# Masked cross-attention: maxima and inverted sums travel through DRAM instead of PE, and the subtraction runs six steps behind its group

## The chip, the cores and the metric

The kernel runs on one core of a Trainium2 chip. Its engines are PE (matrix products and transposes, into PSUM), DVE (elementwise work and reductions), ACT (activation functions and copies), POOL (elementwise work on SBUF) and SP (issues transfers). Each runs its own program in order and meets the others in semaphores. The metric is the time of one execution on the device in microseconds; less is better.

## The reference

The model refines 8 x 64 rows of width 256 in four layers of cross-attention, self-attention and a feed-forward part, everything in float32. The change touches the cross-attentions of layers L1 and L3, which are the same function with other widths of the keys' heads:

```python
q = (text_hidden @ Wq).reshape(B, T_text, N_HEADS, HEAD_DIM).transpose(0, 2, 1, 3)
k = (vision_tokens @ Wk).reshape(B, T_vis, N_KV_HEADS, HEAD_DIM).transpose(0, 2, 1, 3)
...
scores = jnp.einsum('bhtd,bhsd->bhts', q, k) / scale
scores = jnp.where(mask, scores, -jnp.inf)
attn = jax.nn.softmax(scores, axis=-1)
attn = jnp.nan_to_num(attn, nan=0.0)
out = jnp.einsum('bhts,bhsd->bhtd', attn, v)
...
x = x + _L1_xattn_ref(_layernorm(x, axis=-1), ctx_1024, mask_BxS2_bf1, L1_xattn_Wq, ...)
```

There are 8 batch elements, 64 queries, 16 heads and 1601 context tokens of width 128.

## The kernel before

The kernel is one program of stages, one after the other. In the masked cross-attentions `head_queries` folds the key weights into the queries, `context_columns` (kind "mask") does the attention over the raw context, and `heads_out` applies the value and output weights. The change lies in `context_columns`.

A *group* is one batch element and one half of the heads: 8 heads x 64 queries = 512 columns. There are 16 groups (NG). The context is cut into 13 tiles of up to 128 tokens (NT), so the loop has 208 steps (NI). Every engine runs the same loop over steps i, and does in step i what is due there: the score product of tile i, and the later parts of older tiles, by fixed distances.

- PE multiplies the tile of context with the queries into one of three PSUM banks (line 512). ACT copies the scores from there into the ring `probs` of 20 tiles in SBUF (line 648), and DVE takes the running maximum over the tiles of a group into `top` (lines 731 and 733).
- At the group's end PE turns `top` in four 128x128 transposes (line 544), DVE reduces it to `most`, [128, 4] (line 755): the maximum of column 128 b + c lies in partition c, element b. PE then spreads it over all partitions by four transposes of a broadcast column, into a PSUM bank (line 553).
- SUB = NT + 3 steps after the score product DVE subtracts that bank from the tile in `probs` (line 710), a step later ACT takes the exponential (line 629), and another step later PE multiplies with the context's rows (line 529) while POOL adds the tile to the sums `acc` (lines 807 and 810).
- When a group is through, PE turns `acc` (line 562), DVE reduces, clamps and inverts it to `rest`, [128, 4] (lines 760, 763 and 773), PE spreads it (line 573), and DVE multiplies the group's result in `M.QT` by it (line 785, the division).
- SP loads the keys and rows of the context, 800 and 832 KB for a batch element, two ahead.

The order on each engine is written out by the loop; `due(i, late)` says which group has its turn in step i.

Of the kernel before, what the change touches and what calls it, by code (L numbers as in the profile page):

```python
# [8 lines left out]
ALU = mybir.AluOpType  # L9
ACT = mybir.ActivationFunctionType  # L10
AX = mybir.AxisListType
F32 = mybir.dt.float32
# [3 lines left out]
P = 128  # L16
BATCH, SEQ, DIM = 8, 64, 256
# [334 lines left out]
def context_columns(nc, M, A, kind, scale, W, source):  # L352

    norm, dca = kind == "rms", kind == "dca"
    U, HG = 2, 8
    N = HG * SEQ
    main = CTX - 16 if dca else CTX
    tiles = [(lo, min(main, lo + P)) for lo in range(0, main, P)]
    NT = len(tiles)
    SPAN = U * NT  # L360
    NG = U * BATCH
    NI = NG * NT
    SUB, EXP, VAL = NT + 3, NT + 4, NT + 5
    RING, BANKS, KEYS = 20, 3, 3 if norm else 2
    V_BANKS, M_BANKS = ((3, 7), (5, 6)) if kind == "mask" else ((3,), (5,))
    T_BANK, X_BANK = 4, 6
    HALF = 2 * BANK
    LEAD = {"mask": 0, "rms": SPAN + 4, "dca": SPAN}[kind]
# [3 lines left out]
    with ExitStack() as ctx:  # L372
        def sb(name, shape, dt=F32):
            return ctx.enter_context(nc.sbuf_tensor(unique(name), shape, dt))
        ctxT = source.keysT
        probs, top, acc = sb("probs", [P, RING, N]), sb("top", [P, 2, N]), sb("acc", [P, 2, N])
        most, rest = sb("most", [P, 2, 4]), sb("rest", [P, 2, 4])
        if not dca:
            rows = source.rows
        if kind == "mask":  # L380
            hidden8, hidden = source.hidden8, sb("hidden", [P, BATCH, NT])
        if norm:
            wk, ksq = source.wk, sb("ksq", [P, 2, HALF])
            rk, var, aid = (sb(n, [P, 3, NT, HEADS]) for n in ("rk", "key_var", "key_aid"))
# [7 lines left out]
        with stage(nc, "ready", "scored", "by_act",  # L392
                   "by_dve", "maxed", "top_turned", "most_ready", "most_spread", "shifted", "exped", "valued", "summed",
                   "value_kept", "sum_turned", "sum_ready", "sum_clamped", "rest_ready", "rest_spread", "divided", "folded",
                   "projected", "squared", "reduced", "var_ready", "root_ready", "step", "scaled", "vals_kept", "keys_biased",
                   "keys_scaled", "keys_turned", "keys_kept") as (block, S):
            keys_in, rows_in = source.keys_in, source.rows_in
            flat = M.psum[:, :, :].rearrange("p a b -> p (a b)")
            STEPS = range(-LEAD, NI + VAL + 6)

            def at(i):

# [39 lines left out]

            @block.sync
            def _(sp):
                for s in range(2, BATCH):
                    if s >= KEYS:
                        if dca:
                            sp.wait_ge(S["projected"], NT * (s - KEYS + 1))
                        else:
                            sp.wait_ge(S["scored"], SPAN * (s - KEYS + 1))  # L450
                        source.load_keys(s)
                    if not dca:
                        sp.wait_ge(S["valued"], SPAN * (s - 1))
                        source.load_rows(s)

            @block.tensor
            def _(pe):
# [38 lines left out]
                for i in STEPS:  # L496
                    if i == 0 and norm:
                        pe.wait_ge(S["squared"], LEAD)
                    if 0 <= i < NI:
                        g, s, t, lo, hi, m = at(i)  # L500
# [37 lines left out]
                    g = due(i, NT)  # L538
                    if g is not None:
                        pe.wait_ge(S["maxed"], NT * (g + 1))  # L540
                        if g >= 2:
                            pe.wait_ge(S["divided"], g - 1)
                        for b in range(4):
                            last = nc.tensor.transpose(M.bank[T_BANK][:, b * P:(b + 1) * P], top[:, g % 2, b * P:(b + 1) * P],
                                                       M.ident[:, :])
                        last.then_inc(S["top_turned"], 1)
                    g = due(i, NT + 2)
                    if g is not None:
                        pe.wait_ge(S["most_ready"], g + 1)
                        if g >= len(M_BANKS):  # L550
                            pe.wait_ge(S["shifted"], NT * (g + 1 - len(M_BANKS)))
                        for b in range(4):
                            last = nc.tensor.transpose(M.bank[M_BANKS[g % len(M_BANKS)]][:, b * P:(b + 1) * P],  # L553
                                                       most[:, g % 2, b:b + 1].broadcast_to([P, P]), M.ident[:, :])
                        last.then_inc(S["most_spread"], 1)
# [7 lines left out]
                                                       M.ident[:, :])  # L563
                        last.then_inc(S["sum_turned"], 1)
                    g = due(i, NT + VAL + 3)
                    if g is not None:
                        pe.wait_ge(S["rest_ready"], g + 1)
                        for b in range(4):
                            if dca:
                                last = nc.tensor.matmul(M.bank[T_BANK][32 * b:32 * b + 32, 0:P], apart[:, g % 2, b, :],  # L570
                                                        M.ident[:, :], start=True, stop=True)
                            else:
                                last = nc.tensor.transpose(M.bank[T_BANK][:, b * P:(b + 1) * P],
                                                           rest[:, g % 2, b:b + 1].broadcast_to([P, P]), M.ident[:, :])
                        last.then_inc(S["rest_spread"], 1)
# [83 lines left out]
            def _(dve):  # L659
# [43 lines left out]
                for i in STEPS:  # L703
                    if 0 <= i - SUB < NI:
                        g, s, t, lo, hi, m = at(i - SUB)
                        x = probs[0:m, (i - SUB) % RING, :]
                        wait_kept(dve, i - SUB)
                        if t == 0:
                            dve.wait_ge(S["most_spread"], g + 1)
                        nc.vector.tensor_tensor(x, x, M.bank[M_BANKS[g % len(M_BANKS)]][0:m, :], ALU.subtract).then_inc(S["shifted"], 1)  # L710
# [41 lines left out]
                    g = due(i, NT + 1)  # L752
                    if g is not None:
                        dve.wait_ge(S["top_turned"], g + 1)
                        nc.vector.tensor_reduce(most[:, g % 2, :], turned, AX.X, ALU.max).then_inc(S["most_ready"], 1)
                    g = due(i, NT + VAL + 1)
                    if g is not None:
                        z = rest[:, g % 2, :]
                        dve.wait_ge(S["sum_turned"], g + 1)
                        nc.vector.tensor_reduce(z, turned, AX.X, ALU.add).then_inc(S["sum_ready"], 1)  # L760
                        if kind == "mask":
                            dve.wait_ge(S["sum_ready"], g + 1)
                            nc.vector.tensor_scalar(z, z, 1e-30, None, ALU.max).then_inc(S["sum_clamped"], 1)
                            dve.wait_ge(S["sum_clamped"], g + 1)
                        else:
                            dve.wait_ge(S["sum_ready"], g + 1)
                        if dca:
                            step(nc.vector.reciprocal(z, z))
                            nc.vector.tensor_tensor(apart[:, g % 2, :, :], z.unsqueeze(2).broadcast_to([P, 4, 32]),
                                                    pair[:, :].unsqueeze(1).broadcast_to([P, 4, 32]),  # L770
                                                    ALU.mult).then_inc(S["rest_ready"], 1)
                        else:
                            nc.vector.reciprocal(z, z).then_inc(S["rest_ready"], 1)
                    g = due(i, NT + VAL + 4)
                    if g is not None:
                        dve.wait_ge(S["rest_spread"], g + 1)
                        dve.wait_ge(S["value_kept"], g + 1)
                        if dca:
# [2132 lines left out]
```

## Time and profile before

| what | time |
|---|---|
| three runs | 3456.58 us median (3451.17 to 3458.02) |
| the profiled execution | 3450.75 us, span 3449.0 us |
| first masked stage, first score product to first product of the next stage | 1304.88 to 1704.13 us |
| second masked stage, the same | 2783.34 to 3182.56 us |

The span is the time from the first to the last instruction of the profiled execution. The rows below come from its page and trace. A timeline row gives start, duration, engine, line of the kernel, operation, what it writes and reads, and how many instructions it merges; in brackets stands the idle time ahead of it and what ended that. PE's products of 512 columns count two instructions each, because a float32 product is issued in two halves.

### The profile page before, as it was taken

Reading aid. Unit: us, or ns where it says so; the run is one execution under the profiler, and the core shown is the slowest. Engines: PE = TensorE matmul, PEld = TensorE weight load, DVE = VectorE, ACT = ScalarE, POOL = GpSimd, SP = SyncE. Lnnn points to the kernel's source line nnn. Section 1 sums busy time; section 2 is a strip of 40 time slices with the busy share of each in tenths; the row PEclk is TensorE's granted clock in tenths of the full one; section 3 lists DMA queues with packets and bytes.
Section 4 is the critical chain, followed back from the end, with each engine's and each line's share of the span. In section 5 each row is a group of like instructions: output and inputs, shape, how many; then the busy total and the mean of one; then the engine's idle time right before and its main releaser. Section 6 shows DMA issues by size and latency. Waiting matters only on the chain. (4 is left out here: it accounts for less than half of the span.)

```text
span 3449.0 us, 34408 instructions
## 1 busy us (share of the span) xinstructions
PE 2934.5 (85%) x10305; PEld 1458.9 (42%) x10306; DVE 2316.0 (67%) x3735; ACT 1689.9 (49%) x3381; POOL 1176.4 (34%) x992
## 2 busy tenths in 40 slices
PE   7999999998898989999942267888876699999897
PEld 3344444443555654444431132333334444444564
DVE  4688888889166537888567647777776368886143
ACT  2556665565243226666420236666652156665243
POOL 0023333336100004666533004655571036666002
PEclk9999999999899999999976579999987899999998
DMA  2100000000150011010010100000001211100401
GB/s 107 37 0 20 20 20 20 20 11 1 51 141 1 1 70 50 30 39 30 1 63 12 39 10 20 11 10 11 1 1 44 83 40 39 39 30 1 113 1 44
DMA packets 73481, 110.48 MB, mean 32 GB/s; under 512 B 15792, under 2 KB 61776, under 8 KB 71888
## 3 DMA queue, kind: packets, MB, share of 16 engines
q1 hardware_dynamic: 73296, 108.29, 9.7%
q8 instruction: 83, 1.36, 0.2%
q14 instruction: 102, 0.84, 0.1%
HBM read 107.23 MB, written 1.05 MB: 31 GB/s over the span
## 5 line engine op out<-in xcount | busy, mean ns | idle before, releaser
L810 POOL TENSOR_TENSOR acc<-acc,probs 128x512 f32<-128x512 f32 (+2 forms) x768 | 982.8, 1280 | 764.1 <-ACT probs L629 731.3
L529 PE MATMUL psum<-probs,ctx_rows 128*128 128x512 f32 (+1 forms) x1248 | 633.7, 594 | 17.4 <-ACT probs L629 7.7
L512 PE MATMUL psum<-QT,ctxT 128*128 128x512 f32 (+1 forms) x1248 | 634.1, 594 | 4.5 <-ACT ksq L583 2.7
L710 DVE TENSOR_TENSOR probs<-probs,psum 128x512 f32<-128x512 f32 (+2 forms) x832 | 558.3, 675 | 7.2 <-PE psum L553 7.0
L648 ACT COPY probs<-psum 128x512 f32<-128x512 f32 (+2 forms) x624 | 362.9, 582 | 204.6 <-PE psum L512 201.1
L466 PE MATMUL psum<-wk_sb,ctxT 128*128 128x512 f32 (+1 forms) x832 | 389.6, 596 | 10.5 <-ACT ksq L583 9.3
L529 PEld LDWEIGHTS psum<-probs,ctx_rows 128*128 128x128 f32 (+1 forms) x1248 | 233.8, 190 | 320.9 <-issue 283.6
L733 DVE SCALAR_TENSOR_TENSOR top<-psum,hidden,top 128x512 f32<-128x512 f32 (+1 forms) x384 | 287.5, 749 | 121.7 <-ACT probs L648 118.8
L583 ACT ACTIVATE ksq<-psum 128x1024 f32<-128x1024 f32 (+1 forms) x208 | 212.7, 1023 | 284.9 <-PE psum L466 277.3
L629 ACT ACTIVATE probs<-probs,hidden 128x512 f32<-128x512 f32 (+1 forms) x416 | 299.0, 723 | 56.7 <-DVE probs L710 54.7
L807 POOL COPY acc<-probs 128x512 f32<-128x512 f32 x64 | 39.2, 613 | 840.6 <-ACT probs L629 840.6
L512 PEld LDWEIGHTS psum<-QT,ctxT 128*128 128x128 f32 (+1 forms) x1248 | 216.7, 186 | 226.0 <-issue 206.8
L629 ACT ACTIVATE probs<-probs 128x512 f32<-128x512 f32 (+2 forms) x416 | 259.8, 627 | 57.6 <-DVE probs L710 57.0
L664 DVE TENSOR_REDUCE key_var<-ksq 128x8 f32<-128x1024 f32 (+1 forms) x208 | 251.7, 1211 | 16.2 <-ACT ksq L583 16.2
L466 PEld LDWEIGHTS psum<-wk_sb,ctxT 128*128 128x128 f32 (+1 forms) x832 | 153.0, 186 | 221.5 <-issue 164.1
L512 PE MATMUL psum<-QT,keysT 128*128 128x512 f32 (+1 forms) x416 | 230.9, 639 | 1.2 <-ACT keysT L607 1.2
L737 DVE TENSOR_TENSOR top<-probs,top 128x512 f32<-128x512 f32 x192 | 145.0, 755 | 94.0 <-ACT probs L644 89.5
L737 DVE TENSOR_TENSOR top<-psum,top 128x512 f32<-128x512 f32 x192 | 132.2, 688 | 105.1 <-ACT probs L648 104.6
L795 POOL TENSOR_TENSOR kn<-kn,rk 128x256 f32<-128x256 f32 (+1 forms) x104 | 62.7, 625 | 266.4 <-DVE rk L694 266.4
L480 PE MATMUL psum<-wkv,ctxT 128*128 128x512 f32 (+1 forms) x208 | 115.7, 643 | 5.6 <-ACT vals L592 3.7
L644 ACT ACTIVATE probs<-psum,rk 128x64 f32<-128x64 f32 x512 | 111.4, 335 | 0.8 <-PE psum L512 0.8
L525 PEld LDWEIGHTS psum<-probs,vals 128*32 128x32 f32 (+1 forms) x1664 | 34.0, 111 | 182.2 <-issue 82.9
(440 smaller groups left out, 3910.7 us busy)
## 6 DMA issues: line engine op xcount, KB each, us to landing
ctx_rows<-in_ctx_rows SPq DMA_DIRECT2D x24, 832.0 KB, 4.5
ctxT<-in_ctx_T SPq DMA_DIRECT2D x24, 800.5 KB, 5.2
ctxT<-in_ctx_T SPq DMA_DIRECT2D x8, 792.5 KB, 4.4
wq_sb<-in_L_xattn_Wq SPq DMA_DIRECT2D x3, 2048.0 KB, 7.5
wo_sb<-in_L_xattn_Wo SPq DMA_DIRECT2D x3, 2048.0 KB, 9.4
wd<-in_L_ffn_wd SPq DMA_DIRECT2D x1, 3072.0 KB, 11.7
w_q<-in_L_attn_w_aq SPq DMA_DIRECT2D x8, 256.0 KB, 3.1
w_o<-in_L_attn_w_ao SPq DMA_DIRECT2D x1, 2048.0 KB, 10.3
```

The lines of the kernel that those rows point to most:

```text
L466: last = nc.tensor.matmul(M.bank[bank + j][0:hi - lo, :], ctxT[:, s % KEYS, lo:hi], wk[:, half * HALF + j * BANK:half * HALF + (j + 1) * B ...
L480: nc.tensor.matmul(M.bank[X_BANK + t % 2][0:hi - lo, :], ctxT[:, s % KEYS, lo:hi], wkv[:, :], start=True, stop=True).then_inc(S["projected ...
L512: nc.tensor.matmul(M.bank[i % BANKS][0:m, :], key, M.QT[:, s, HG * (g % U):HG * (g % U + 1), :], start=True, stop=True).then_inc(S["scored ...
L529: last = nc.tensor.matmul(M.bank[V_BANKS[g % len(V_BANKS)]], rows[0:m, s % 2, t, :], probs[0:m, j % RING, :], start=t == 0, stop=t == NT - 1)
L583: nc.scalar.square(ksq[0:hi - lo, v % 2, :], flat[0:hi - lo, bank * BANK:bank * BANK + HALF]).then_inc(S["squared"], 1)
L629: nc.scalar.activation(x, x, ACT.Exp, bias=bias, scale=scale).then_inc(S["exped"], 1)
L648: nc.scalar.copy(probs[0:m, i % RING, :], M.bank[i % BANKS][0:m, :]).then_inc(S["by_act"], 1)
L664: nc.vector.tensor_reduce(var[0:hi - lo, s % SLOTS, t, HG * half:HG * (half + 1)], ksq[0:hi - lo, v % 2, :].rearrange("p (h d) -> p h d", ...
L710: nc.vector.tensor_tensor(x, x, M.bank[M_BANKS[g % len(M_BANKS)]][0:m, :], ALU.subtract).then_inc(S["shifted"], 1)
L733: last = nc.vector.scalar_tensor_tensor(x, bank, hidden[0:m, s, t:t + 1], x, ALU.add, ALU.max)
L737: last = nc.vector.tensor_tensor(x, kept if norm else bank, x, ALU.max)
L810: nc.gpsimd.tensor_tensor(a, a, x, ALU.add).then_inc(S["summed"], 1)
```

## The change

In the masked loops the two small tiles `most` and `rest` are no longer spread by PE. SP stores each one to a small array in DRAM and, when it has landed, loads it back with a broadcast, so that all 512 values stand in each partition of a new SBUF tile (`maxima`, `inverse`). They stand there in the order in which they were stored, c before b, and DVE reads them with a step of four elements. The distance SUB grows from NT + 3 to NT + 6, and EXP, VAL and all that follows move with it; the division comes six instead of four steps after VAL. The ring has 24 tiles instead of 20. The other two kinds keep their code.

```diff
-    SUB, EXP, VAL = NT + 3, NT + 4, NT + 5
-    RING, BANKS, KEYS = 20, 3, 3 if norm else 2
+    SUB = NT + (6 if kind == "mask" else 3)
+    EXP, VAL = SUB + 1, SUB + 2
+    RING, BANKS, KEYS = 24 if kind == "mask" else 20, 3, 3 if norm else 2
...
+            inverse, beside = sb("inverse", [P, 2, N]), A["inverses"]
+            maxima, aside = sb("maxima", [P, 2, N]), A["maxima"]
...
+                def spread_most(g):
+                    if not 0 <= g < NG:
+                        return
+                    sp.wait_ge(S["most_ready"], g + 1)
+                    if g >= 2:
+                        sp.wait_ge(S["shifted"], NT * (g - 1))
+                    sp.dma_start(aside[g % 2], most[:, g % 2, :]).then_inc(S["most_stored"], 16)
+                    sp.wait_ge(S["most_stored"], 16 * (g + 1))
+                    sp.dma_start(maxima[:, g % 2, :], aside[g % 2].rearrange("p b -> (p b)").unsqueeze(0).broadcast_to([P, N])).then_inc(S["most_spread"], 16)
...
+                masked = kind == "mask"
+                if masked:
+                    spread_most(0)
+                for s in range(2, BATCH + 3 if masked else BATCH):
+                    if masked:
+                        spread_rest(U * s - 5)
+                    if KEYS <= s < BATCH:
...
                         source.load_keys(s)
-                    if not dca:
+                    if masked:
+                        spread_most(U * s - 3)
+                        spread_rest(U * s - 4)
+                        spread_most(U * s - 2)
+                    if not dca and s < BATCH:
                         sp.wait_ge(S["valued"], SPAN * (s - 1))
                         source.load_rows(s)
...
                         if g >= 2:
-                            pe.wait_ge(S["divided"], g - 1)
+                            pe.wait_ge(S["sum_ready"] if kind == "mask" else S["divided"], g - 1)
...
                     g = due(i, NT + 2)
-                    if g is not None:
+                    if g is not None and kind != "mask":
...
                     g = due(i, NT + VAL + 3)
-                    if g is not None:
+                    if g is not None and kind != "mask":
...
+                        if kind == "mask":
+                            if t == 0:
+                                dve.wait_ge(S["most_spread"], 16 * (g + 1))
+                            x = x.rearrange("p (b c) -> p b c", b=4)
+                            nc.vector.tensor_tensor(x, x, maxima[0:m, g % 2, :].rearrange("p (c b) -> p b c", b=4), ALU.subtract).then_inc(S["shifted"], 1)
...
+                        if g >= 2 and kind == "mask":
+                            dve.wait_ge(S["most_stored"], 16 * (g - 1))
...
-                    g = due(i, NT + VAL + 4)
+                    g = due(i, NT + VAL + DIVIDE)
                     if g is not None:
-                        dve.wait_ge(S["rest_spread"], g + 1)
+                        if kind == "mask":
+                            dve.wait_ge(S["rest_loaded"], 16 * (g + 1))
...
+                        if kind == "mask":
+                            x = M.QT[:, g // U, HG * (g % U):HG * (g % U + 1), :].rearrange("p (b e) q -> p b e q", e=2)
+                            nc.vector.tensor_tensor(x, x, inverse[:, g % 2, :].rearrange("p (e q b) -> p b e q", b=4, e=2),
+                                                    ALU.mult).then_inc(S["divided"], 1)
```

`spread_rest` is the same as `spread_most` for `rest`, `beside` and `inverse`; it waits for `rest_ready` and, two groups back, for `divided`. In the changed kernel the subtraction is line 745, POOL's addition keeps its code.

On DVE, at the start of the first masked loop (`top` is the running maximum, `most` its reduction, `probs` the ring of tiles), there stands before:

```order
L731 TENSOR_SCALAR top<-psum,hidden 128x512
L733 SCALAR_TENSOR_TENSOR top<-psum,hidden,top 128x512
L755 TENSOR_REDUCE most<-psum 128x4
L733 SCALAR_TENSOR_TENSOR top<-psum,hidden,top 128x512
L710 TENSOR_TENSOR probs<-probs,psum 128x512
```

and in the changed kernel:

```order
L770 TENSOR_SCALAR top<-psum,hidden 128x512
L772 SCALAR_TENSOR_TENSOR top<-psum,hidden,top 128x512
L796 TENSOR_REDUCE most<-psum 128x4
L772 SCALAR_TENSOR_TENSOR top<-psum,hidden,top 128x512 x4
L745 TENSOR_TENSOR probs<-probs,maxima 128x512
```

Three more maxima stand ahead of the first subtraction, and its second operand is the SBUF tile `maxima` instead of a PSUM bank.

On PE, in the middle of the first masked loop, a group has these rows before, from the turning of `top` to the spreading of `rest` (L512 is a score product, L529 a value product):

```order
L544 MATMUL psum<-ident,top 128x128 x4
L512 MATMUL psum<-QT,ctxT 128x512
L529 MATMUL psum<-probs,ctx_rows 128x512
L512 MATMUL psum<-QT,ctxT 128x512
L529 MATMUL psum<-probs,ctx_rows 128x512
L553 MATMUL psum<-ident,most 128x128 x4
L512 MATMUL psum<-QT,ctxT 128x512
...
L562 MATMUL psum<-ident,acc 128x128 x4
...
L573 MATMUL psum<-ident,rest 128x128 x4
```

and in the changed kernel, from the turning of `top` on:

```order
L577 MATMUL psum<-ident,top 128x128 x4
L545 MATMUL psum<-QT,ctxT 128x512
L562 MATMUL psum<-probs,ctx_rows 128x512
L545 MATMUL psum<-QT,ctxT 128x512
L562 MATMUL psum<-probs,ctx_rows 128x512
L545 MATMUL psum<-QT,ctxT 128x512
L562 MATMUL psum<-probs,ctx_rows 128x512
```

The blocks of `most` and `rest` are gone from PE; those of `top` and `acc` stay.

## Rows read from the trace of the kernel before

**Rows 1.** Table of windows, masked loop: us, busy time by engine, PEclk, DMA, GB/s

```profile
1500.00:1550.00 50.00, 50.00 (x145) 23.77 (x144) 41.31 (x65) 34.48 (x58) 33.37 (x28) 1.00 0.10 34
```

**Rows 2.** Timeline of PE, first masked loop, one group

```profile
1499.99 0.60 PE L573 MATMUL psum<-ident,rest 128*128 128x128 f32 x4
1500.43 1.02 PE L512 MATMUL psum<-QT,ctxT 128*128 128x512 f32 x2
...
1524.07 0.60 PE L573 MATMUL psum<-ident,rest 128*128 128x128 f32 x4
```

**Rows 3.** Timeline of DVE and POOL, first masked loop, the same group

```profile
1503.38 0.68 DVE L710 TENSOR_TENSOR probs<-probs,psum 128x512 f32<-128x512 f32 x1
1503.97 0.74 DVE L733 SCALAR_TENSOR_TENSOR top<-psum,hidden,top 128x512 f32<-128x512 f32 x1
...
1507.92 1.27 POOL L810 TENSOR_TENSOR acc<-acc,probs 128x512 f32<-128x512 f32 x1 [0.34 <-ACT probs L629]
...
1511.80 0.68 DVE L755 TENSOR_REDUCE most<-psum 128x4 f32<-128x512 f32 x1
...
1515.66 0.61 POOL L807 COPY acc<-probs 128x512 f32<-128x512 f32 x1 [0.49 <-ACT probs L629]
...
1521.98 0.57 DVE L763 TENSOR_SCALAR rest<-rest 128x4 f32<-128x4 f32 x1
1522.59 0.18 DVE L773 RECIPROCAL rest<-rest 128x4 f32<-128x4 f32 x1
```

**Rows 4.** Timeline of DVE and POOL in the first cross-attention, outside the masked loops

```profile
472.23 1.26 POOL L810 TENSOR_TENSOR acc<-acc,probs 128x512 f32<-128x512 f32 x1 [2.17 <-ACT probs L629]
472.70 1.34 DVE L737 TENSOR_TENSOR top<-probs,top 128x512 f32<-128x512 f32 x1
...
827.24 1.28 POOL L810 TENSOR_TENSOR acc<-acc,probs 128x512 f32<-128x512 f32 x1 [0.44 <-ACT probs L629]
827.28 0.68 DVE L710 TENSOR_TENSOR probs<-probs,psum 128x512 f32<-128x512 f32 x1
...
828.59 0.69 DVE L737 TENSOR_TENSOR top<-probs,top 65x512 f32<-65x512 f32 x1
828.70 1.71 POOL L810 TENSOR_TENSOR acc<-acc,probs 128x512 f32<-128x512 f32 x1 [0.19 <-ACT probs L629]
```

**Rows 5.** Groups of ACT by line and form: busy us, mean ns, idle before

```profile
L648 ACT COPY probs<-psum 128x512 f32<-128x512 f32 x576 | 335.1, 582 | 188.8 <-PE psum L512 185.3
L592 ACT COPY vals<-psum 128x256 f32<-128x256 f32 x96 | 35.8, 372 | 110.7 <-DVE kn L673 96.1 <-PE psum L480 14.6
L1574 ACT COPY vT<-psum 128x256 f32<-128x256 f32 x4 | 2.4, 598 | 1.1 <-PE psum L1562 1.1
```

**Rows 6.** Timeline at the start of the first masked stage

```profile
1304.88 12.45 PE L512 MATMUL psum<-QT,ctxT 128*128 128x512 f32 x28 [0.93 <-PEq L56]
...
1320.77 0.68 DVE L755 TENSOR_REDUCE most<-psum 128x4 f32<-128x512 f32 x1
```

**Rows 7.** Timeline at the end of the first masked stage

```profile
1682.79 16.81 POOL L810 TENSOR_TENSOR acc<-acc,probs 128x512 f32<-128x512 f32 x12
...
1699.65 1.12 PE L562 MATMUL psum<-ident,acc 128*128 128x128 f32 x4 [5.98 <-POOL acc L810]
...
1701.53 0.17 DVE L763 TENSOR_SCALAR rest<-rest 128x4 f32<-128x4 f32 x1
...
1701.97 1.12 PE L573 MATMUL psum<-ident,rest 128*128 128x128 f32 x4 [1.20 <-DVE rest L773]
...
1704.13 3.75 PE L830 MATMUL psum<-QT,wv_sb 128*128 128x512 f32 x4 [1.04 <-PEq L56]
```

**Rows 8.** Transfers by tile: queue, count, KB each, us from issue to landing

```profile
ctxT<-in_ctx_T SPq DMA_DIRECT2D x24, 800.5 KB, 5.2
...
scratch<-O SPq DMA_DIRECT2D x8, 64.0 KB, 2.6
...
br<-in_L_ffn_br SPq DMA_DIRECT2D x1, 4.0 KB, 2.4
```

More of the change, by code:

```diff
@@ L391, in context_columns @@
         SLOTS = 3 if norm else 1
-        with stage(nc, "ready", "scored", "by_act",
+        with stage(nc, "ready", "scored", "rest_stored", "rest_loaded", "most_stored", "by_act",
                    "by_dve", "maxed", "top_turned", "most_ready", "most_spread", "shifted", "exped", "valued", "summed",
@@ L398, in context_columns @@
             flat = M.psum[:, :, :].rearrange("p a b -> p (a b)")
-            STEPS = range(-LEAD, NI + VAL + 6)
+            DIVIDE = 6 if kind == "mask" else 4
+            STEPS = range(-LEAD, NI + VAL + DIVIDE + 2)
             def at(i):
@@ L444, in _, with spread_rest @@
             def _(sp):
-                for s in range(2, BATCH):
-                    if s >= KEYS:
+                def spread_most(g):
[7 more added lines that the diff above has]
+                    sp.dma_start(maxima[:, g % 2, :], aside[g % 2].rearrange("p b -> (p b)").unsqueeze(0).broadcast_to([P, N])).then_inc(S["most_spread"], 16)
+                def spread_rest(g):
+                    if not 0 <= g < NG:
+                        return
+                    sp.wait_ge(S["rest_ready"], g + 1)
+                    if g >= 2:
+                        sp.wait_ge(S["divided"], g - 1)
+                    sp.dma_start(beside[g % 2], rest[:, g % 2, :]).then_inc(S["rest_stored"], 16)
+                    sp.wait_ge(S["rest_stored"], 16 * (g + 1))
+                    sp.dma_start(inverse[:, g % 2, :], beside[g % 2].rearrange("p b -> (p b)").unsqueeze(0).broadcast_to([P, N])).then_inc(S["rest_loaded"], 16)
+                masked = kind == "mask"
[5 more added lines that the diff above has]
+                    if KEYS <= s < BATCH:
                         if dca:
@@ L707, in _ @@
                         wait_kept(dve, i - SUB)
-                        if t == 0:
-                            dve.wait_ge(S["most_spread"], g + 1)
-                        nc.vector.tensor_tensor(x, x, M.bank[M_BANKS[g % len(M_BANKS)]][0:m, :], ALU.subtract).then_inc(S["shifted"], 1)
+                        if kind == "mask":
[3 more added lines that the diff above has]
+                            nc.vector.tensor_tensor(x, x, maxima[0:m, g % 2, :].rearrange("p (c b) -> p b c", b=4), ALU.subtract).then_inc(S["shifted"], 1)
+                        else:
+                            if t == 0:
+                                dve.wait_ge(S["most_spread"], g + 1)
+                            nc.vector.tensor_tensor(x, x, M.bank[M_BANKS[g % len(M_BANKS)]][0:m, :], ALU.subtract).then_inc(S["shifted"], 1)
                     if 0 <= i < NI:
@@ L759, in _ @@
                         dve.wait_ge(S["sum_turned"], g + 1)
+                        if g >= 2 and kind == "mask":
+                            dve.wait_ge(S["rest_stored"], 16 * (g - 1))
                         nc.vector.tensor_reduce(z, turned, AX.X, ALU.add).then_inc(S["sum_ready"], 1)
@@ L773, in _ @@
                             nc.vector.reciprocal(z, z).then_inc(S["rest_ready"], 1)
-                    g = due(i, NT + VAL + 4)
+                    g = due(i, NT + VAL + DIVIDE)
                     if g is not None:
-                        dve.wait_ge(S["rest_spread"], g + 1)
+                        if kind == "mask":
+                            dve.wait_ge(S["rest_loaded"], 16 * (g + 1))
+                        else:
+                            dve.wait_ge(S["rest_spread"], g + 1)
                         dve.wait_ge(S["value_kept"], g + 1)
-                        if dca:
+                        if kind == "mask":
+                            x = M.QT[:, g // U, HG * (g % U):HG * (g % U + 1), :].rearrange("p (b e) q -> p b e q", e=2)
+                            nc.vector.tensor_tensor(x, x, inverse[:, g % 2, :].rearrange("p (e q b) -> p b e q", b=4, e=2),
+                                                    ALU.mult).then_inc(S["divided"], 1)
+                        elif dca:
                             x, o = part[:, g % 2, :], M.OT[:, g % U, g // U * SEQ:(g // U + 1) * SEQ]
@@ L2906 @@
     A["scratch"] = nc.dram_tensor("scratch", (BATCH, HEADS, SEQ, 16), F32, kind="Internal").ap()
+    A["inverses"] = nc.dram_tensor("inverses", (2, P, 4), F32, kind="Internal").ap()
+    A["maxima"] = nc.dram_tensor("maxima", (2, P, 4), F32, kind="Internal").ap()
     out = nc.dram_tensor("out_x", (BATCH, SEQ, DIM), F32, kind="ExternalOutput").ap()
```

## Prediction

> **What bounds the kernel now.** The page's head comes first, but its shares are means over twelve layers; the two masked loops have to be read by themselves. The table of windows shows that inside them PE is busy all of the time, 50.00 of 50 us at a granted clock of 1.00, while DVE has 41, ACT 34 and POOL 33 us [rows 1]. PE's timeline says that it waits for nothing there: a block of four transposes takes 0.44 us from its start to the next product, and the same block, that of the inverted sums, comes back after 24.08 us [rows 2]. Less four such blocks and over 13 steps that is 1.72 us for a step, one score product and one value product of 0.86 us. So PE alone sets the pace of a group. DVE keeps up: a subtraction holds it for 0.60 us, a maximum takes 0.74 us [rows 3].
>
> Two things look harmless today. The first is how DVE and POOL get on. In the first cross-attention, outside the masked loops, DVE takes a maximum of two tiles that both lie in SBUF (line 737), while POOL adds. With POOL idle at its start it takes 0.69 us [rows 4]. Behind a running addition it takes 1.34 us and ends at 474.04, 0.55 us after POOL's end at 473.49. The other way round POOL's addition grows from 1.28 to 1.71 us when DVE's operation has just started, and ends at 830.41, 1.13 us after DVE's end at 829.28. So the two exclude each other. DVE's operations with an operand in PSUM take no part: its subtraction at 827.28 keeps its 0.68 us beside POOL's addition at 827.24, and that its 1.28 us [rows 4]. In the masked loop DVE's big operations are all of that kind; only the 128x4 clamp (line 763) shows the exclusion, 0.57 us there against 0.17 us when POOL is idle [rows 3, 7]. The second is the end of a masked stage: POOL's last twelve additions take 16.81 us, 1.40 us each, and PE waits for the last of them [rows 7].
>
> **The change, part by part.** *PE.* Two of the four blocks of a group go, 0.88 us, so PE alone would need 23.2 us for a group. In a stage 14 blocks of each kind lie in the part that PE paces (the maxima of group 0 belong to the start; those of group 15 and the last two sums to the end): 28 x 0.44 = 12.3 us for a stage, 24.6 us for both. This is all there is to win.
>
> *The subtraction: exclusion.* Its second operand moves from PSUM to the new tile maxima, so all 13 subtractions of a group become operations on two SBUF tiles, and the division a fourteenth; POOL has 13 operations in the same time. If each waits for the other, a step costs 0.55 us (subtraction behind addition) and 1.13 us (addition behind subtraction) [rows 4], 1.68 us: almost PE's 1.72 us already.
>
> *The subtraction: its read.* The maxima arrive as [128, 4] and are read with the four blocks apart, so consecutive elements lie 16 bytes apart. No operation of before reads so. The lower bound of the price is nothing. The upper bound is the nearest row: ACT's copy of 128x256 takes 372 ns into consecutive elements and 598 ns where line 1574 writes them 64 bytes apart. Consecutive copies grow from 372 to 582 ns between 256 and 512 elements, 0.82 ns an element with 162 ns fixed; the scattered one is (598 - 162) / 256 = 1.70 ns an element, twice as much [rows 5]. I take twice for DVE too, since that row is the only one with elements so far apart: its 0.69 us for 512 elements hold about 0.53 us that double. So a subtraction behind an addition costs 0.55 + 0.53 = 1.08 us, and a step 1.08 + 1.13 = 2.21 us. The Trainium skill (SBUF — State Buffer, section "Door 1: The DMA port swizzle", its note on cachelines) says that SBUF has lines of 16 bytes and that each access which crosses to a new line pays a penalty; by it this read would pay at every element. [...]
>
> *A group.* 13 x 2.21 = 28.7 us. One of POOL's thirteen is a copy, 0.61 against 1.27 us [rows 3]: 0.7 us less. The division adds 1.1 us. A maximum of 0.74 us hides beneath POOL's 1.13 us; a reduction of 0.68 us behind it sticks out by 0.3 us, and the one of the sums with its clamp and reciprocal (0.68 + 0.57 + 0.18) by 1.0 us [rows 3]. Sum: 28.7 - 0.7 + 1.1 + 1.3 = 30.4 us in place of 24.08 us. PE's 23.2 us and ACT lie beneath it.
>
> *A stage.* Start: the maxima of group 0 are ready at 1321.45, 16.6 us after the first score at 1304.88 [rows 6]. Store and broadcast load I take from small transfers of before, 2.6 and 2.4 us from issue to landing [rows 8]: the first subtraction starts at 21.6 us. Then 16 x 30.4 = 486.4 us. End: the last addition 1.1 us; transposes, reduction, clamp and reciprocal 2.4 us, as from 1699.60 to 1701.97 [rows 7]; store and load 5.0 us where PE's spread took 1.12 us; the division 1.2 us and 0.3 us to the next stage: 10.0 us. Together 518 us, against 1704.13 - 1304.88 = 399.25 us now [rows 6, 7]: 119 us more, and 238 us for both stages.
>
> *What costs nothing.* The 64 pairs of transfers lie on SP's queue among the loads of keys and rows. SP's order follows the steps (keys at step 26k, maxima one step later), so no transfer stands behind a wait for a later step. But the maxima of every second group stand behind 800 KB that take 5.2 us [rows 8], 10.2 us in all. Five steps of 2.3 us (30.4 / 13) are 11.5 us and hide it; at PE's 1.72 us they would be 8.6 us, and the subtraction would come up to 1.6 us late there. The later subtraction with the ring of 24 leaves three tiles between a value product and the reuse of its tile, where two were before. PE's new wait, for the summed group instead of the division, ends earlier than the old one.
>
> Sum: 3450.75 + 238 = 3689 us against the profiled execution's own time. The median of three runs is 5.8 us higher than that, less than this sum resolves. Prediction: 3690 us.
>
> **The rivals.** *R1, exclusion without the price of the read* (0.28): DVE reads the maxima at full rate. Its group is 13 x 1.68 - 0.7 + 0.6 + 1.3 = 23.0 us, just under PE's 23.2 us, if each is ready when the other ends. But where DVE comes a moment late, a round lasts from POOL's end at 828.52 to its end at 830.41, 1.89 us [rows 4], and a group 25.8 us. At the lower end a stage wins 12.3 us, loses 3.9 us in the transfers of its end, 1.3 us in those of its start (5.0 - 1.1, less three score products that now come first), and 6.9 us because POOL's last 19 additions alternate with subtractions at 1.68 instead of 1.40 us (5.3) and three more of them stand there (4.2, less three value products of 0.86): 0 us. At the upper end it is 21.6 + 16 x 25.8 + 9.5 = 444 us. R1 thus spans 3451 to 3540 us, its middle 3495. The Trainium skill (VectorE: DVE Perf Modes, section "Mode 1× (REGULAR) — the baseline") names weird strides among what this mode takes at one result per cycle; by that rule R1 would hold.
>
> *R2, no exclusion for this pair and no price* (0.07): the subtraction of line 745 and POOL's addition run side by side. Then PE keeps the pace: 24.6 us less, and for each stage 3.9 + 1.3 + 1.6 us more at its ends: 3440 us, faster. It decides from the point where a round of DVE and POOL stays under PE's 1.72 us and POOL keeps its 1.27 us. For it: the masked loop of before shows POOL undisturbed. Against it: every pair of two SBUF tiles in the rows excludes POOL.
>
> *R3, the price without exclusion* (0.05): DVE alone then needs 13 x (0.60 + 0.53 + 0.74) + 2 x 0.68 + 0.75 + 1.13 = 27.5 us a group: 3450.75 + 32 x 3.4 + 10 = 3570 us.
>
> **How the numbers follow.** The forecast gets 0.60; its own range is 3640 us (a read at 1.8 times: 0.11 us less on 14 operations of 32 groups, 49 us) to 3770 us (DVE late, 0.2 us on each of 416 steps). The range of 8 in 10 reaches down to 3460 us, into R1, and up to 3770. Under 0.2%, 7 us, is about what a measurement can't tell from no change. Faster: R2 and a trace of R1, 0.08. Within: R1's lower end, 0.07. Slower: the rest, 0.85.
>
> **What would show it.** After, the subtraction's minimum, unhindered by POOL, is 1.2 us (0.69 if R1 holds), its mean 1.3 to 1.7 us. POOL's additions in the masked loops rise from 1.27 to some 2 us (1.27 if R2 holds). PE falls to about 38 of 50 us there, with gaps that ACT's exponentials end. A group lasts 30 us. DVE waits for the transfers at the two ends of a stage alone. The prediction is wrong if PE stays at 50 of 50 us, if the subtraction's minimum is 0.69 us, or if the granted clock falls so far in PE's new gaps that PE becomes the bound again.

## The result and the profile after

| kernel | median us | ratio to before, 95% interval | group us | stage 1 us | stage 2 us |
|---|---|---|---|---|---|
| before | 3456.04 | 1 | 24.08 | 399.25 | 399.22 |
| changed | 3652.47 (3651.83 to 3657.82) | 1.0574 [1.0556, 1.0592] | 29.55 | 499.76 | 501.28 |

A stage is counted as ahead of the prediction, from its first score product to the first product of the next stage. The profiled executions differ by 3651.91 - 3450.75 = 201.2 us, and the two masked stages by 100.5 + 102.1 = 202.6 us: all of the loss lies there. First the same stretch as in [rows 1], the table of windows (us, busy time and count of each engine, PEclk, DMA, GB/s):

```profile
1500.00:1550.00 50.00, 42.69 (x105) 16.98 (x104) 49.86 (x53) 26.68 (x46) 45.37 (x24) 1.00 0.19 50
```

PE fell from 50.00 to 42.69, DVE rose from 41.31 to 49.86, POOL from 33.37 to 45.37 of 50 us, with the clock still at 1.00, its 2.4 GHz. DVE has no gap left. PE's timeline gives the length of a group:

```profile
1484.00 0.66 PE L577 MATMUL psum<-ident,top 128*128 128x128 f32 x4 [0.86 <-DVE top L772]
...
1513.58 0.66 PE L577 MATMUL psum<-ident,top 128*128 128x128 f32 x4 [0.85 <-DVE top L772]
```

That is 29.58 us, where [rows 2] had 24.08, and PE waits for DVE's maximum ahead of the block. The operations behind it, as groups by line and form (count, busy us, mean ns), from 1350 to 1750 us:

```profile
L860 POOL TENSOR_TENSOR acc<-acc,probs 128x512 f32<-128x512 f32 x149 | 310.3, 2082 | 41.3 <-ACT probs L662 21.0 <-POOL acc L860 0.9
L745 DVE TENSOR_TENSOR probs<-probs,maxima 128x512 f32<-128x512 f32 x164 | 242.6, 1479 | 0.0
...
L772 DVE SCALAR_TENSOR_TENSOR top<-psum,hidden,top 128x512 f32<-128x512 f32 x150 | 111.1, 740 | 0.0
L857 POOL COPY acc<-probs 128x512 f32<-128x512 f32 x14 | 20.8, 1486 | 0.0
...
L826 DVE TENSOR_TENSOR QT<-QT,inverse 128x512 f32<-128x512 f32 x13 | 13.9, 1072 | 0.0
```

Against [rows 3] the subtraction grew from 0.68 to 1.48 us, POOL's addition from 1.27 to 2.08, its copy from 0.61 to 1.49. The maximum, with an operand in PSUM, kept 0.74 us. DVE's timeline shows the round that this makes, from one subtraction to the next, and below it stands the summary of line 745 (minimum/median/maximum in ns; the shapes are counted on a part of the 416 operations):

```profile
1511.38 1.49 DVE L745 TENSOR_TENSOR probs<-probs,maxima 128x512 f32<-128x512 f32 x1
...
1512.79 0.73 DVE L772 SCALAR_TENSOR_TENSOR top<-psum,hidden,top 65x512 f32<-65x512 f32 x1
...
1513.45 1.50 DVE L745 TENSOR_TENSOR probs<-probs,maxima 128x512 f32<-128x512 f32 x1
```

```profile
L745 DVE TENSOR_TENSOR probs<-probs,maxima x416: 1041/1506/2161, 1324.4 to 3367.0; 128x512 f32<-128x512 f32 x128, 65x512 f32<-65x512 f32 x11
its engine sat idle before it (us, times) until:
  DMA maxima<-maxima: 4.7, 2
who waited for it (us, times):
  ACT probs L662: 440.3, 412
```

A round lasts 2.07 us. Even unhindered the subtraction needs 1.04 us, and ACT waits for it 412 of 416 times. For the maxima's transfers DVE waits 4.7 us in all, and 11.2 us for those of the inverted sums, each in two places: the way through memory is hidden, all but the ends of a stage. There the timeline answers to [rows 6, 7]:

```profile
1302.24 12.45 PE L545 MATMUL psum<-QT,ctxT 128*128 128x512 f32 x28 [0.93 <-PEq L56]
...
1324.44 1.06 DVE L745 TENSOR_TENSOR probs<-probs,maxima 128x512 f32<-128x512 f32 x1 [2.39 <-DMA maxima<-maxima]
```

```profile
1793.30 0.66 PE L595 MATMUL psum<-ident,acc 128*128 128x128 f32 x4 [0.63 <-POOL acc L860]
...
1800.61 1.06 DVE L826 TENSOR_TENSOR QT<-QT,inverse 128x512 f32<-128x512 f32 x1 [5.50 <-DMA inverse<-inverses]
...
1802.00 3.57 PE L880 MATMUL psum<-QT,wv_sb 128*128 128x512 f32 x4 [8.03 <-PEq L56]
```

The first subtraction starts 22.2 us after the first score, and from the last transposes to the next stage it is 8.7 us, where it was 4.5.

### The profile page after: what moved, and what is told of

The parts are those of the page before. It is cut to its first block and busy times, and to the rows that moved or that the text cites. A ratio compares the mean times of both kernels' runs of the same rounds, so it can differ in the third digit from the quotient of the medians.

```text
span 3650.2 us, 34113 instructions
## 1 busy us (share of the span) xinstructions
PE 2991.0 (82%) x10050; PEld 1427.1 (39%) x10050; DVE 2642.5 (72%) x3735; ACT 1681.5 (46%) x3381; POOL 1499.1 (41%) x992
## 5 line engine op out<-in xcount | busy, mean ns | idle before, releaser
L860 POOL TENSOR_TENSOR acc<-acc,probs 128x512 f32<-128x512 f32 (+2 forms) x768 | 1282.1, 1669 | 641.9 <-ACT probs L662 579.0
L562 PE MATMUL psum<-probs,ctx_rows 128*128 128x512 f32 (+1 forms) x1248 | 674.6, 627 | 108.4 <-ACT probs L662 92.6
L545 PE MATMUL psum<-QT,ctxT 128*128 128x512 f32 (+1 forms) x1248 | 643.7, 603 | 4.8 <-ACT ksq L616 2.7
L745 DVE TENSOR_TENSOR probs<-probs,maxima 128x512 f32<-128x512 f32 (+1 forms) x416 | 620.0, 1496 | 4.7 <-DMA maxima<-maxima 4.7
L857 POOL COPY acc<-probs 128x512 f32<-128x512 f32 x64 | 64.2, 1003 | 830.9 <-ACT probs L662 830.9
L749 DVE TENSOR_TENSOR probs<-probs,psum 128x512 f32<-128x512 f32 (+2 forms) x416 | 279.0, 675 | 5.2 <-PE psum L586 5.2
L2824 POOL TENSOR_TENSOR X<-X,z 128x256 f32<-128x256 f32 x32 | 23.2, 726 | 250.9 <-ACT z L2814 249.7
```

What stands on the lines that cost most here:

```text
L545: nc.tensor.matmul(M.bank[i % BANKS][0:m, :], key, M.QT[:, s, HG * (g % U):HG * (g % U + 1), :], start=True, stop=True).then_inc(S["scored ...
L562: last = nc.tensor.matmul(M.bank[V_BANKS[g % len(V_BANKS)]], rows[0:m, s % 2, t, :], probs[0:m, j % RING, :], start=t == 0, stop=t == NT - 1)
L745: nc.vector.tensor_tensor(x, x, maxima[0:m, g % 2, :].rearrange("p (c b) -> p b c", b=4), ALU.subtract).then_inc(S["shifted"], 1)
L860: nc.gpsimd.tensor_tensor(a, a, x, ALU.add).then_inc(S["summed"], 1)
```

## The experiments

The theory: DVE and POOL exclude each other in operations on SBUF tiles alone, and the read with a step of 16 bytes costs some 0.36 us more. Rivals: that the read costs nothing, that it alone costs, that the transfers or the distance of six steps do. All ratios are to the kernel before on the same chip; a time without a ratio is a single run.

**Consecutive reads.** The tiles are stored element by element, so that DVE reads consecutive elements; the lines of the inverted sums change in the same way:

```diff
-sp.dma_start(aside[g % 2], most[:, g % 2, :]).then_inc(S["most_stored"], 16)
+sp.dma_start(aside[g % 2].rearrange("b p -> p b"), most[:, g % 2, :], allow_slow_non_contiguous=True).then_inc(S["most_stored"], 16)
...
-nc.vector.tensor_tensor(x, x, maxima[0:m, g % 2, :].rearrange("p (c b) -> p b c", b=4), ALU.subtract).then_inc(S["shifted"], 1)
+nc.vector.tensor_tensor(x, x, maxima[0:m, g % 2, :], ALU.subtract).then_inc(S["shifted"], 1)
```

> The changed kernel, but the two small tiles are stored in memory block by block, so that the 512 maxima and the 512 inverted sums stand in each partition in the order of the columns and DVE reads them as consecutive elements. All else stays, the operations on two SBUF tiles too. Theory (exclusion and a price of the read of some 0.36 us): the subtraction's minimum falls from 1.04 to 0.69 us, the round of DVE and POOL from 2.07 to 1.70 us, POOL's additions from 2.07 to about 1.7 us; a group takes about 24 us and the kernel 3462 us (3445 to 3530). Rival A (the read costs next to nothing, the round is made by the order of waits between DVE, ACT and POOL): minimum and group stay, 3650 us. Rival B (only the read costs, there is no exclusion): the same 0.69 us, but POOL's additions are back at 1.27 us, and PE paces at 23.2 us a group, some 3440 us.

3857.60 us, 1.1155 [1.1137, 1.1174]: every expected time was missed, because the edit brought a cost of its own. From 1400 to 1500 us the transfers by tile (KB, us from issue to landing) were:

```profile
inverses<-rest SPq DMA_DIRECT2D x3, 2.0 KB, 8.9
maxima<-most SPq DMA_DIRECT2D x3, 2.0 KB, 12.1
```

The changed kernel's stores of the same 2 KB took 1.9 and 1.4 us there. DVE now waited 170.3 us for maxima, and 234.4 us for inverted sums. The subtraction's own part came out as the theory had it, 658 ns at the least and 692 in the median. The run shows the price of the read, but says nothing on the group.

**A step of two.** Two halves of 8 bytes instead of one piece of 16 for each partition; DVE reads the maxima with a step of two elements:

```diff
-A["maxima"] = nc.dram_tensor("maxima", (2, P, 4), F32, kind="Internal").ap()
+A["maxima"] = nc.dram_tensor("maxima", (2, 2, P, 2), F32, kind="Internal").ap()
...
-nc.vector.tensor_tensor(x, x, maxima[0:m, g % 2, :].rearrange("p (c b) -> p b c", b=4), ALU.subtract).then_inc(S["shifted"], 1)
+nc.vector.tensor_tensor(x, x, maxima[0:m, g % 2, :].rearrange("p (h c b) -> p h b c", h=2, b=2), ALU.subtract).then_inc(S["shifted"], 1)
```

> The changed kernel, but the maxima are stored in two halves, so that DVE reads them with a step of two elements (8 bytes) in place of four; the inverted sums stay at four. If the price of the read goes with the distance between elements (each element at 16 bytes pays, at 8 bytes every second one): minimum of the subtraction 0.86 us, group about 27 us, 3575 us. If any step pays the same: 1.04 us, 29.5 us, 3650 us. If only a step of 16 bytes pays: 0.69 us, 24 us, 3470 us.

3526.5 us, a group of 25.1 us. From the summary of line 745 and PE's timeline:

```profile
L745 DVE TENSOR_TENSOR probs<-probs,maxima x416: 658/1024/2302, 1330.9 to 3241.9; 128x512 f32<-128x512 f32 x128, 65x512 f32<-65x512 f32 x11
```

```profile
1468.85 0.66 PE L577 MATMUL psum<-ident,top 128*128 128x128 f32 x4
...
1493.95 0.66 PE L577 MATMUL psum<-ident,top 128*128 128x128 f32 x4
```

The third case holds for the read: 8 bytes cost nothing (0.66 us as with consecutive elements), 16 bytes 0.38 us. What the exclusion leaves was expected too low, 24 instead of 25.1 us.

**Both tiles with a step of two**, all else as changed:

> The changed kernel with maxima and inverted sums both stored in two halves and read with a step of two; POOL adds all columns. Theory (exclusion without a price of the read): as the run with the maxima alone at a step of two, less 0.37 us for each of 32 divisions if DVE paces: 3515 to 3526 us, a group of about 24.8 us, subtraction 0.66 us at the least. Rival (the step of the sums matters little, DVE waits for POOL anyway): 3526 us.

3511.16 us, 1.0168 [1.0153, 1.0184], a group of 24.7 us, stages of 427.7 and 426.8 us: the theory's group, and a time just below its 3515 to 3526 us. This is the first rival's case made real: exclusion without the price of the read.

**POOL adds one column of 512**, the sums of the others are left out and the clamp is 1; the read stays at a step of four. The line serves all cross-attentions, so that the two others get shorter too; only the masked stage and its groups can be compared:

```diff
-nc.gpsimd.tensor_tensor(a, a, x, ALU.add).then_inc(S["summed"], 1)
+nc.gpsimd.tensor_tensor(a[:, 0:1], a[:, 0:1], x[:, 0:1], ALU.add).then_inc(S["summed"], 1)
```

> The changed kernel, but POOL's addition adds only the first of the 512 columns (the sums of the other columns are left out, and the clamp is 1 instead of 1e-30). The read with a step of four stays. Theory (POOL's port time costs the round 1.13 us): without POOL's operations DVE alone makes the group, 13 x (0.96 + 0.74) + 2 x 0.68 + 0.35 + 1.06 = 24.9 us, the subtraction's mean falls from 1.48 to 1.04 us, the kernel takes about 3470 us. Rival A (DVE's own operations make the round): group 29.5 us, 3650 us. If the read were paid only in the presence of POOL: subtraction 0.69 us, group 23.2 us, 3420 us.

3449.99 us, group 24.2 us, stage 1 411.0 us. The group is near the theory's 24.9 us and far from the rival's 29.5. The subtraction's mean is 1.09 us, its minimum 1.04. Its timeline shows the exclusion at its plainest:

```profile
1499.02 1.09 DVE L745 TENSOR_TENSOR probs<-probs,maxima 128x512 f32<-128x512 f32 x1
1499.28 0.89 POOL L860 TENSOR_TENSOR acc<-acc,probs 128x1 f32<-128x1 f32 x1 [0.77 <-ACT probs L662]
...
1500.68 0.68 DVE L796 TENSOR_REDUCE most<-psum 128x4 f32<-128x512 f32 x1
1500.94 0.19 POOL L860 TENSOR_TENSOR acc<-acc,probs 128x1 f32<-128x1 f32 x1 [0.77 <-ACT probs L662]
```

An addition of one column takes 0.19 us beside a reduction out of PSUM. Beside the subtraction it takes 0.89 us and ends at 1500.17, 0.06 us after the subtraction's end at 1500.11: it had waited for it. This is no single case. Of the 384 such additions of both stages 311 start during a subtraction or a division, and 307 of those end 0.06 or 0.07 us after it; of the other 73, 71 take 0.19 us.

**Consecutive reads and one column**, those two edits together:

> Both edits together: consecutive reads, and POOL adds one column of 512 (the sums of the others are left out, clamp 1). Theory: nothing but PE is left, 23.2 us a group at 50 of 50 us, and the ends of a stage lose POOL's slow additions: about 3420 us, and this is all that the freed blocks of PE can give. Rival (the transfers or the chain of six steps bind): DVE waits for maxima at each group's start, group over 24 us, 3450 us or more.

3813.69 us; DVE waits 167.4 us for maxima and 239.2 us for inverted sums, so the slow stores decide again and the run answers nothing else.

**A step of two for both tiles, and one column**:

> The changed kernel with both obstacles off: maxima and inverted sums stored in two halves and read with a step of two, and POOL adds only one of the 512 columns (the sums of the others are left out, clamp 1). Theory: PE paces at 23.2 us a group, 50 of 50 us, subtraction 0.66 us; the ends of the stages also lose POOL's slow additions; about 3415 us. Rival (something else in the change binds, waits for transfers or the order of the steps): group 24 us or more, 3440 us or more.

3423.58 us, a group of 23.20 us, PE 50.00 of 50 us: this is PE's own pace without the two blocks. The time came near the expected one for another reason, though. The masked stages took 400.7 and 397.5 us, no less than before. The kernel is faster since the other two cross-attentions are shorter: the first masked stage starts at 1292.21 instead of 1304.88, and 1063.1 instead of 1079.2 us lie between the two stages. The 10 to 12 us that PE wins inside a stage go at its ends: 9.6 us from the last transposes to the next stage instead of 4.5, and 8.2 us from the first reduction of the maxima to the first subtraction instead of 1.5. DVE also waits 30.6 us in 29 places for maxima that now come late, but PE keeps its 23.20 us a group.

**The distance alone.** The kernel before with SUB = NT + 6 and a ring of 24:

> The kernel before with nothing but the two numbers of the change: the subtraction six steps behind the group instead of three, a ring of 24 tiles; PE spreads maxima and inverted sums as before. Theory (the distance costs nothing but three more additions of POOL at a stage's end): PE stays at 50 of 50 us, 24.08 us a group, and the two ends of stages cost 1.6 us each, 3459 us, not to be told from 3456. Rival (the distance or the ring is part of the loss, through later reuse of tiles): more than 7 us slower, with gaps of PE inside the loop.

3460.64 us, 1.0011 [1.0002, 1.0020]; PE 50.00 of 50 us, a group of 24.08 us. The stages took 401.7 and 401.5 us, 2.5 and 2.2 us more than before. The distance has less than 5 of the 202.6 us.

**The sums alone** through memory, maxima by PE, distance and ring as before:

> The sums' part of the change alone: the inverted sums go through memory and are read with a step of four, the maxima are spread by PE as before, distance three and ring of 20 as before. Theory: 13 of 14 operations that meet POOL are gone, so PE paces again and wins its block of 0.44 us a group, 14 groups of a stage, 6.2 us; the transfers at the stage's end take back 3.9 us; 3451 us. Rival A (one operation on two SBUF tiles a group is enough to shift POOL and with it PE): 3460 us or more, gaps of PE in the loop. Rival B (the loss came from the transfers of the sums): near 3550 us.

3454.49 us, 0.9996 [0.9987, 1.0005]; stages of 399.1 and 399.9 us. A group takes 23.64 us, 0.44 less, as PE's block is worth, 5.7 us in the loop. From the last transposes to the next stage it is 9.1 us instead of 4.5, and another 1.0 us goes between the stage's last two blocks of transposes, those of `top` and of `acc`: together they take it back.

**The sums alone, those of the last group by PE.** The others are now stored in two halves and read with a step of two, a second difference to the run before; the cut shows the first:

```diff
-if g is not None and kind != "mask":
+if g is not None and (kind != "mask" or g == NG - 1):
...
-dve.wait_ge(S["rest_loaded"], 16 * (g + 1))
+memory = kind == "mask" and g < NG - 1
+if memory:
+    dve.wait_ge(S["rest_loaded"], 16 * (g + 1))
+else:
+    dve.wait_ge(S["rest_spread"], 1 if kind == "mask" else g + 1)
```

> As the run with the sums alone, but the inverted sums of the last group of a stage are spread by PE, since nothing hides the transfers there, and the others are stored in two halves, so that DVE reads them with a step of two. Theory: the 3.9 us at each stage's end come back, so 6.2 us a stage are left, 3444 us, 0.35% faster than before. Rival (PE does not pace, or the division's wait for memory delays what is queued behind it on DVE): no gain, 3456 us.

3440.79 us, 0.9954 [0.9941, 0.9966]: 0.46% faster. The stages took 395.0 and 395.2 us, 8.3 us less together, which is 0.24%. The other 6 us lie outside, in stages whose code is the same, and are not explained; the first masked stage starts at 1298.99 us instead of 1304.88, and it does so too in the run of the distance alone, which leaves the sums as they were.

**The last two groups by PE:**

> As the run in which the inverted sums go through memory and PE spreads those of a stage's last group, but PE spreads those of the last two groups: in that run DVE stood 4.12 us before the division of the last group but one, waiting for its transfer. Theory (POOL's additions pace the end of a stage, so that wait is hidden): no further gain, the masked stage stays at 395 us where before has 399.25, and the kernel at about 3441 us. Rival (that wait holds up the subtractions that POOL lives on): up to 4 us less a stage, 3433 us. In either case it says whether the gain of about 0.4% holds on another chip; if only the 4.2 us a stage seen in the trace are real, the ratio is 0.9975.

3453.10 us, 0.9996 [0.9987, 1.0005], stages of 398.5 and 398.3 us. Neither case holds: the gain is gone. PE's timeline names what took it:

```profile
1435.26 0.66 PE L562 MATMUL psum<-ident,top 128*128 128x128 f32 x4 [0.16 <-DVE top L751]
...
1459.28 0.66 PE L562 MATMUL psum<-ident,top 128*128 128x128 f32 x4 [0.16 <-DVE top L751]
```

24.02 us a group: PE waits for the group's last maximum. On DVE the division stands two operations ahead of it, waits for its transfer and then runs beside POOL's addition:

```profile
1456.64 1.32 DVE L805 TENSOR_TENSOR QT<-QT,inverse 128x512 f32<-128x512 f32 x1 [0.41 <-DMA inverse<-inverses]
...
1458.49 0.74 DVE L751 SCALAR_TENSOR_TENSOR top<-psum,hidden,top 65x512 f32<-65x512 f32 x1
```

The division's median is 1.44 us here and 0.68 in the run before it, whose loop has the same code. From the second to the fourteenth group of a stage, counted from one turning of `top` to the next, in both runs every group with a division of 1.08 us or more took 23.95 to 24.02 us, and every group with one of 0.68 us took 23.64 to 23.70. There were 20 slow divisions of 26 here and 10 in the run before, and each ends 0.55 us after the addition beside which it started. Tenths of a microsecond decided. This makes some 3 of the 6.6 us between the stages of the two runs; another 2.4 us lie in the fifteenth group, and some 6 us more between the two kernels lie outside these stages.

**The division one step later** (DIVIDE = 7; the last group by PE), with two halves and with one piece:

> The inverted sums through memory in two halves, the last group's by PE, as in the run that was 0.46% faster, but the division comes one step later (seven steps after the value product instead of six). In the run with the last two groups by PE, whose gain was lost, the division waited up to 0.5 us for its transfer, came beside POOL's addition (1.44 us, median), and the group's last maximum, on which PE waits, came late in most groups (24.01 us a group instead of 23.64). Theory: one step later the division stands behind that maximum and its transfer has landed, so PE keeps 23.64 us in every group: stage 393 to 394 us against 399.25, kernel 10 to 12 us faster, ratio 0.997. Rival (the gain of 0.46% was real and has another source, in the sums by PE of one group only): 0.9954 again. Rival (PE waits for a maximum in any case): stage 398 us, ratio 0.9995.

> The same, but the sums are stored in one piece and read with a step of four: the store lands in 1.4 us instead of 3.1, the division takes 1.06 us instead of 0.68. Theory: DVE has 8 of 50 us to spare, so the slower division costs nothing and the faster store gives nothing now: as the run with two halves, ratio 0.997. Rival (0.4 us more on DVE beside POOL's additions makes the next maximum late): stage 395 to 398 us, ratio up to 0.9995.

Two halves: 3446.49 us, 0.9971 [0.9959, 0.9983], both stages 393.9 us. One piece, read with a step of four: 3445.45 us, 0.9966 [0.9954, 0.9979], stages of 394.6 and 394.7 us. PE's timeline of the first:

```profile
1458.56 0.60 PE L562 MATMUL psum<-ident,top 128*128 128x128 f32 x4
...
1482.20 0.60 PE L562 MATMUL psum<-ident,top 128*128 128x128 f32 x4
```

From the second to the fourteenth every group of both runs and both stages takes 23.64 us, as the theory had it, and PE does not wait. Both versions are about 0.3% faster than the kernel before, which the stages' 10.6 and 9.1 us account for; the division at 1.09 us costs next to nothing against 0.68.

## Why the prediction was right or wrong

*The direction and the mechanism* were right: the forecast was 3690 us, 238 us more for the two stages, and 202.6 us were measured. PE was the bound and lost that place to DVE and POOL. Two terms of a group were off in opposite directions, so that the time came nearer than its parts.

*The exclusion* was right. The 0.55 us of an operation of DVE behind POOL's addition came back in every slow division of the sums' runs. With the price of the read gone, in the run with both tiles at a step of two, subtractions with one maximum between them start 1.65 us apart in the mean of the middle of both stages, where 1.68 was worked out. But this mean is no steady round: single ones last from 1.24 to 2.34 us, so that its closeness is in part luck. The group of 24.7 us lay inside the range of 23.0 to 25.8 us given for the first rival, whose 3451 to 3540 us held the measured 3511.

*The price of the read* was the term mis-sized: 0.53 us by ACT's row [rows 5], twice an element's time, but 0.38 us measured (1.04 less 0.66). So the round was 2.07 instead of 2.21 us, and 13 x 0.14 = 1.8 us a group, 58 us over 32 groups, were too much; it is more than the whole miss of 35 us. The factor of two was an estimate from a write of ACT at 64 bytes, and no row of before showed DVE with such a step. The Trainium skill (Advanced Engine Details and Errata, section "Memory Cachelines") says that SBUF's lines have 16 bytes and that two hits on a line are needed to absorb its latency. The runs agree: with two elements in 16 bytes the read is free, with one it pays 0.38 us for 512 elements. The rule of the Trainium skill that the prediction weighed against it (VectorE: DVE Perf Modes, section "Mode 1× (REGULAR) — the baseline": weird strides at one result per cycle) does not hold at a step of 16 bytes, where the subtraction took 1.04 us instead of 0.66.

*The rest of a group* was taken too low. 30.4 us less those 1.8 are 28.6 us, and 29.55 were measured. DVE's timeline in the changed kernel shows where most of the 0.9 us lie:

```profile
1485.97 1.50 DVE L745 TENSOR_TENSOR probs<-probs,maxima 128x512 f32<-128x512 f32 x1
...
1488.05 0.69 DVE L796 TENSOR_REDUCE most<-psum 128x4 f32<-128x512 f32 x1
1488.65 1.08 DVE L826 TENSOR_TENSOR QT<-QT,inverse 128x512 f32<-128x512 f32 x1
1489.63 2.15 DVE L745 TENSOR_TENSOR probs<-probs,maxima 128x512 f32<-128x512 f32 x1
...
1492.37 1.08 DVE L745 TENSOR_TENSOR probs<-probs,maxima 128x512 f32<-128x512 f32 x1
```

The round with the maxima's reduction and the division lasts 3.66 us and the one behind it 2.74, because its subtraction of 2.15 us has met an addition of POOL. Together they are 2.3 us longer than two rounds of 2.07, where 0.3 + 1.1 = 1.4 us had been added.

*The ends.* The start was 22.2 us where 21.6 was worked out. The end, from the last transposes on, was 8.7 us, near the 8.9 us that the sum held behind the last addition. Single landings were off: the broadcast load took 4.0 to 4.2 us instead of 2.4, the store 1.4 to 1.9 instead of 2.6.

*What would show it.* The subtraction's minimum was 1.04, not 1.2 us, its mean 1.48 us. POOL's addition of 2.08 us and ACT's exponentials as what PE waits for came as said. PE's busy time did not: 42.7 instead of 38 of 50 us. Waits for transfers appeared at the ends alone, as expected.

*What costs nothing.* The distance cost 2.2 to 2.5 us a stage, not 1.6. At PE's pace the maxima do come late, as the prediction's 8.6 against 10.2 us said.

*The rivals.* No exclusion and no price (3440 us) was too hopeful even as a case: with both obstacles off the two masked stages together won nothing. The price without exclusion was put at a group of 27.5 us; with the read's true price, and POOL's additions cut to one column, it was 24.2 us.

*The two obstacles together.* Each alone costs little: a group takes 23.20 us with neither, 24.2 with the price of the read alone and 24.7 with the exclusion alone, but 29.55 with both. Alone, a round of DVE lasts 1.66 us with the price and 1.65 with the exclusion, in the mean; both lie beneath PE's 1.72 us a step, so that little but reductions, clamp and division sticks out, while the 2.07 us of the two together do not.

## What to carry to other kernels

An operand that moves from PSUM to SBUF can cost more than the work it saves: before taking work from the pacing engine, look up which operations of DVE would then have only SBUF operands, and what POOL does beside them. Lay small tiles out so that a read with a step finds two float32 in every 16 bytes. Test two obstacles apart and together: each may hide beneath the pacing engine, and their sum not. A wait for a transfer belongs behind the operation that the pacing engine waits for, and the last pass of a loop, where nothing hides the transfer, is best left as it was.

## What the runs showed of the hardware that was not expected

- The price of a read with a step does not grow evenly: 0.66 us for 512 elements at steps of 4 and of 8 bytes, 1.04 us at 16.
- A store of 2 KB from 128 partitions landed in 1.4 to 1.9 us as 128 pieces of 16 bytes, in 3.0 to 3.2 us as 256 pieces of 8, and in 8.9 to 12.1 us as 512 pieces of 4.
- POOL's copy of one SBUF tile to another is held up by DVE's subtraction as its addition is: 1.49 instead of 0.61 us, and in 29 of 32 groups it ended 0.48 us after the subtraction.
- Two kernels with the same loop on PE, DVE and POOL had 10 and 20 slow divisions in 26 groups, according to whether the division met an addition of POOL, and a group with one was 0.3 us longer.
